# A second PSUM region for the 128x128 transposes of a transformer block's two feed-forward stages

### What is the reference?

```python
x = L0_attn_x                                   # (4, 4096, 1024) f32
x = x + 0.5 * ffn(layernorm(x), ...)
x = x + attn(layernorm(x), qK, qV, kK, kV, vK, vV, pK, pV, fK, fV)
x = x + 0.5 * ffn(layernorm(x), ...)

def ffn(x, ...):                                # base_w 1024x1024, 8 experts, rank 8
    gating = softmax(x @ router_w.T + router_b).astype(bfloat16)
    return x @ base_w.T + base_b + 2 * sum_e gating[e] * ((x @ lora_A) @ lora_B[e])

def pattention(x, K, V):                        # K, V 1024x1024 (fK, fV 4096x1024)
    return softmax(x @ K.T / 32) @ V

def attn(x, ...):                               # 16 heads of 64, causal
    h = layernorm(x)
    o = causal_sdpa(heads(pattention(h, qK, qV)), heads(pattention(h, kK, kV)),
                    heads(pattention(h, vK, vV)))
    x = pattention(merge(o), pK, pV) + x
    return pattention(layernorm(x), fK, fV) + x
```

### What was edited?

`transp_split` gets a flag `alt`. With it, the second group of four pieces of a call goes to another 512 columns of `psB` (512 to 1023), and the transposes of a group wait for what VectorE had been given before the call began and for the last subtraction that read the same region, in place of all of VectorE's work so far. Five places pass the flag: the FFN's transposes in phase A (first tile and next tile), the h3 transposes of phase A, and the FFN's transposes in the last phase (first tile and next tile). The two calls for h4 in the last phase keep the old form.

```diff
-        def transp_split(src, scol_fn, nch, dsth, dstl, dcol_fn):
-            for b0 in range(0, nch, 4):
+        pts_dv = {0: 0, 1: 0}
+
+        def transp_split(src, scol_fn, nch, dsth, dstl, dcol_fn, alt=False):
+            entry_dv = cx.val("dv")
+            for gi, b0 in enumerate(range(0, nch, 4)):
                 nb = min(4, nch - b0)
-                pts = psB[:, 1536:2048]
-                cx.wait(te, "dv", cx.val("dv"))
+                if alt and gi % 2 == 1:
+                    pts, reg = psB[:, 512:1024], 1
+                else:
+                    pts, reg = psB[:, 1536:2048], 0
+                if alt:
+                    cx.wait(te, "dv", max(entry_dv, pts_dv[reg]))
+                else:
+                    cx.wait(te, "dv", cx.val("dv"))
                 for i in range(nb):
                     c = scol_fn(b0 + i)
                     cx.inc("pe", te.matmul(pts[:, 128 * i:128 * (i + 1)], src[:, c:c + 128],
...
                     cx.inc("dv", ve.tensor_sub(dstl[:, d:d + 128],
                                                pts[:, 128 * i:128 * (i + 1)],
                                                dsth[:, d:d + 128]))
+                pts_dv[reg] = cx.val("dv")
...
             transp_split(lnbuf[0][0], lambda c: 128 * c, NCH,
-                         lnbuf[0][1], lnbuf[0][2], lambda c: 128 * c)
+                         lnbuf[0][1], lnbuf[0][2], lambda c: 128 * c, alt=True)
...
                 transp_split(o_facc, lambda c, _i=i: 1024 * _i + 128 * c, NCH,
-                             h3T_h, h3T_l, lambda c, _i=i: 512 * c + 128 * _i)
+                             h3T_h, h3T_l, lambda c, _i=i: 512 * c + 128 * _i, alt=True)
```

More of the change, by code:

```diff
@@ L367, in build @@
                     transp_split(nb, lambda c: 128 * c, NCH, nTh, nTl,
-                                 lambda c: 128 * c)
+                                 lambda c: 128 * c, alt=True)
                     dv_h1 = cx.val("dv")
```

### Where does the old version spend its time?

How to read it: one execution, slowest core, us unless ns; L and a number is a source line. 1 busy time by engine, 2 the same in 40 slices (tenths; PEclk the granted TensorE clock), 3 DMA queues, 4 the chain that set the end, 5 groups by cost and what they waited for, 6 DMA issues and landing times.

```text
span 10248.6 us, 122753 instructions; the slowest of 8 cores (10186.5 to 10248.6 us)
## 1 busy us (share of the span) xinstructions
PE 6187.9 (60%) x47560; PEld 3451.7 (34%) x47560; DVE 2213.7 (22%) x3882; ACT 1443.5 (14%) x2362; POOL 2127.8 (21%) x1811
## 2 busy tenths in 40 slices
PE   0000006866777686667756666666658869678688
PEld 0000002322333233233345556566623324333233
DVE  0000002121121212111144444444421211211212
ACT  0000002021121202111112222222210110110101
POOL 3333330201202020220233344444410000000000
PEclk9999998977888797888878888888879879889798
DMA  3444432212222221222234444455532223222221
GB/s 92 110 115 131 140 113 90 88 62 80 82 75 76 80 86 64 82 73 84 74 90 128 131 132 144 139 148 149 149 98 82 73 80 99 70 82 99 70 83 58
DMA packets 516673, 998.96 MB, mean 97 GB/s; under 512 B 86851, under 2 KB 103363, under 8 KB 514052
## 3 DMA queue, kind: packets, MB, share of 16 engines
q1 hardware_dynamic: 353028, 689.63, 20.6%
q0 software_dynamic: 84736, 157.72, 5.8%
q10 hardware_dynamic: 78336, 143.76, 4.7%
HBM read 887.79 MB, written 147.13 MB: 101 GB/s over the span
## 4 chain that ended last, share of the span: by engine, by line
PE 45%; DMA 22%; DVE 10%; issue 7%; POOL 6%; ACT 5%; SPq 3%; ACTq 1%; DVEq 0%; POOLq 0%
PE psA L172 13%; PE psA L174 13%; PE psA L173 13%; DMA wb_l<-cc_out 8%; SPq L154 3%; POOL stg_l L262 3%; DVE o_facc L644 2%; PE psB L208 2%; DMA stg_h<-fv 1%; DMA cc_out<-stg_l 1%; DMA stg_h<-fkT 1%; POOL cc_out L154 1%; PE psA L635 1%; ACT trash L183 1%; ACT trash L181 1%
## 5 line engine op out<-in xcount | busy, mean ns | idle before, releaser
L208 PE MATMUL psB<-identt,ht 128*128 128x128 f32 x448 | 105.3, 380 | 1984.5 <-DVE ht L198 1829.6
L172 PE MATMUL psA<-wa_h,wb_h 64*128 64x128 bf16 x4352 | 458.6, 238 | 502.2 <-DMA wb_l<-cc_out 437.7
L208 PEld LDWEIGHTS psB<-identt,ht 128*128 128x128 f32 x448 | 69.2, 192 | 2024.7 <-issue 2024.7
L603 PE MATMUL psB<-PT_h,wb_h 128*65 128x128 bf16 x2176 | 430.7, 235 | 259.1 <-DVE PT_l L746 191.1
L445 POOL TENSOR_TENSOR PT_l<-Pf,PT_h 128x512 bf16<-128x512 f32 x80 | 92.3, 1154 | 2227.8 <-DVE PT_h L442 2227.8
L750 POOL TENSOR_TENSOR PT_l<-stg,PT_h 128x1024 bf16<-128x1024 f32 x136 | 414.0, 3044 | 472.7 <-DVE PT_h L743 472.4
L750 POOL TENSOR_TENSOR PT_l<-o_facc,PT_h 128x1024 bf16<-128x1024 f32 x136 | 415.2, 3053 | 432.5 <-DVE PT_h L743 432.5
L172 PEld LDWEIGHTS psA<-wa_h,wb_h 64*128 64x128 bf16 x4352 | 291.2, 105 | 544.0 <-issue 543.5
L172 PE MATMUL psA<-h3T_h,wb_h 128*128 128x512 bf16 x896 | 352.3, 393 | 187.2 <-DMA wb_l<-pkT_l 65.4
L174 PE MATMUL psA<-wa_h,wb_l 64*128 64x128 bf16 x4352 | 463.4, 239 | 0.0
L173 PE MATMUL psA<-wa_l,wb_h 64*128 64x128 bf16 x4352 | 462.2, 239 | 0.0
(11 more groups left out here) (295 smaller groups left out, 15434.2 us busy)
## 6 DMA issues: line engine op xcount, KB each, us to landing
wb_l<-cc_out ACTq DMA_DIRECT2D x272, 260.0 KB, 3.7
wb_h<-cc_out SPq DMA_DIRECT2D x272, 260.0 KB
wb_l<-cc_out ACTq DMA_DIRECT2D x272, 256.0 KB, 2.9
wb_h<-cc_out SPq DMA_DIRECT2D x272, 256.0 KB
stg<-fkT SPq DMA_DIRECT2D x16, 1024.0 KB
stg<-fv SPq DMA_DIRECT2D x32, 512.0 KB
wb_h<-fkT_h SPq DMA_DIRECT2D x64, 256.0 KB
wb_l<-fkT_l SPq DMA_DIRECT2D x64, 256.0 KB
```

The costliest lines, as they stand in the source:

```text
L172: te.matmul(pap, lh, rh, start=start, stop=False, tile_position=tp)
L603: te.matmul(ob, wb_h[:, vb + 65 * h:vb + 65 * (h + 1)], PT_h[:, pc:pc + 128], start=(i == 0 and h % 4 == 0), stop=False)
```

### How fast was the old version?

| What | Value |
|---|---|
| two timed runs | 10377.19 and 10547.98 us, median 10462.59 us |
| the profiled execution: its own time / its span | 10250.12 / 10248.6 us (core 5) |
| spans of the 8 cores in it | 10186.5 to 10248.6 us, granted TensorE clock 0.869 to 0.871 |
| busy share: TensorE matmul, VectorE, ScalarE, GpSimd | 60%, 22%, 14%, 21% |
| chain that ended last, by engine | TensorE 45%, DMA 22%, VectorE 10%, issue 7%, GpSimd 6%, ScalarE 5% |
| chain that ended last, line 208 (the transposes) | 2% |

### Did it help?

Change in run time: -2.7%.

The changed kernel's timed runs have a median of 10441.88 us (11 runs, 10068.15 to 10802.23) against 10640.4 us for the kernel before (10 runs, 10331.97 to 10953.1); the ratio of comparable runs is 0.9729, with a 95% interval of 0.9635 to 0.9823. In most executions of either kernel the cores of one die or of both are held at a lower mean clock than the usual 0.87 and take longer, so the size of the change is read from executions in which all eight cores show the usual clock. None of the ten runs before came under 10331.97 us; with all cores at 0.87 the kernel before takes 10235.46 and 10237.22 us (timed later) and 10250.12 us (profiled), the changed kernel 10068.15 to 10091.70 us (five executions, the profiled one, 10079.18 us, among them; a sixth, at 0.858 to 0.867, took 10199.33 us and is left out): 10068.15 / 10237.22 = 0.984 to 10091.70 / 10235.46 = 0.986, some 1.4 to 1.6% faster.

What follows compares the result with a forecast made beforehand. The prediction took the kernel to be latency-bound where the change acts; 134 us (phase A) plus 29 us (last phase) gave 163 us off the profiled 10250 us, but the time was put at 10230 us, between 10070 and 10390.

Steps and rivals of the forecast that it cites:

- The ring on the chain: In each transposing call TensorE, ScalarE and VectorE take turns without overlap, on the chain of waits; 6.22 us per phase A call.
- What follows the transposes: In a phase A call, eight transposes (2.0 us), then only the second group's copies, subtractions and hand-overs (2.0 us): about 4.1 us.
- The last phase: At a mostly higher clock there, a call falls from 5.3 to some 3.5 us: 16 x 1.8 = 29 us.
- Nothing given back by the loads: Weight loads following the transposes are released by them and move along, so little was expected to be given back.
- The strongest way to slower: Crowded weight loads or a lower granted clock make later matmuls give back over 163 us: about 10500 us; slower by over 2%, 0.04.
- The time itself: Whole kernel: 163 us off the profiled 10250 us, yet put at 10230 us because timed runs lay above the profiled one.
- phase A's 64 calls: 32 FFN and 32 h3 calls in phase A, each 2.1 us shorter: 134 us.
- The chances: Whole kernel: faster by over 2% 0.15, within 2% 0.81, slower by over 2% 0.04.

### Why was the prediction right, and where its sizes were off?

**The cause.** Before, each call that transposes a tile ran TensorE, ScalarE and VectorE one after the other, twice: 6.22 us for two groups, because the second group's transposes waited for the first group's subtractions. With a second PSUM region the second group starts right behind the first, and a call takes 3.95 us in phase A. The stretches with these 80 calls (32 in the first FFN's blocks and 32 in the loops that transpose h3, both in phase A, and 16 in the second FFN's blocks in the last phase) lose 167 us of about 10236 us, and the rest of the kernel stays as it was, but for the prologue, which differs from one execution to the next. With the region kept but the old wait put back the kernel took 10255.82 us, none of the gain; with the overlap in 32 of the 80 calls alone (those for h3) it took 10166.15 and 10172.16 us, and those calls' stretches were shorter, by 72 us; with all eight pieces in one group, without overlap between engines, it took 10195.88 us and a call 5.42 us. So most of the gain is the overlap. In phase A it goes to the end whole; in the last phase a part of it is lost to a lower granted clock, as told below.

The Trainium skill, page "Perfetto Trace Analysis", section "Optimizing Tensor Performance", advises rotating independent matmul groups through PSUM banks so that one group's evacuation overlaps the next group's matmuls. The trace agrees with the aim, 3.95 us against 6.22; the run with rotation and the old wait, at 10255.82 us, adds that rotation without a narrower wait buys nothing.

**The ring on the chain: right.** The forecast said that no engine overlaps another in a call and that these calls lie on the chain that sets the end. Taking 2.27 us out of a call shortened the FFN blocks of phase A by 69.5 / 32 = 2.17 us and the h3 loops by 72.0 / 32 = 2.25 us per call, against 2.1 forecast.

**What follows the transposes: right in phase A, another engine in the last phase.** The forecast had all eight transposes first and then the second group's copies and subtractions, 2.0 + 2.0 us and about 4.1 for a call. In phase A that is the path: eight transposes in 1.94 us, copies in 0.79, subtractions in 0.88 and three hand-overs make 3.95 us. At the higher clock of the last phase the eight transposes take 1.09 us, and VectorE's eight subtractions, 1.67 us without a pause, set the length instead; the forecast had no path for that, but its 3.5 us for a call is close to the 3.48 measured.

**The last phase: 25.7 us for 29, close by two errors that offset each other.** The forecast took 1.8 us for each of 16 calls. Twelve calls lost 1.86 us; the other four, the first of each block, run at the lower clock and lost 2.26 us, so the calls lost 31 us. But 5.6 us net were paid back by TensorE's clock, which the forecast left out of the sum. One FFN block of the kernel before, tile by tile (stretch, its us, busy us and count of PE, PEld, DVE, ACT and POOL, granted clock, DMA share, GB/s):

```profile
8100.50:8132.31 31.81, 22.57 (x127) 10.92 (x127) 8.29 (x35) 8.94 (x27) 0.00 (x0) 0.71 0.00 1
...
8180.44:8197.71 17.27, 14.82 (x59) 5.94 (x59) 3.23 (x13) 1.76 (x4) 0.00 (x0) 0.90 0.08 31
```

The same first and last tile in the changed kernel:

```profile
7953.24:7980.21 26.97, 21.43 (x127) 10.94 (x127) 8.15 (x35) 8.81 (x27) 0.00 (x0) 0.75 0.00 1
...
8024.61:8043.80 19.19, 16.75 (x59) 6.30 (x59) 3.23 (x13) 1.76 (x4) 0.00 (x0) 0.77 0.07 28
```

The last tile holds none of the changed calls and the same matmuls (59 records), yet takes 1.92 us longer at a mean granted clock of 0.77 in place of 0.90. Over all cores and blocks it is 17.2 before and 19.2 after, 4 x 2.0 = 8 us in all; the tiles ahead of it, at a somewhat higher clock than before, gained some 2 us more than their calls lost.

**Nothing given back by the loads: right.** The other stretches together moved by 4 us, and with the overlap in the h3 calls alone the kernel took 67 us less where those calls lost 72, within what executions differ by.

**The strongest way to slower, crowded loads or a lower clock after shorter pauses, with about 10500 us: did not come about.** The clock did give back, but 8 us in the last tiles, not hundreds. It can take the whole of a small gain, though: with all eight pieces in one group the last phase's 16 calls lost 12 us, and its FFN blocks took 390.2 us against 388.4 before.

**The time itself: the base was wrong.** The forecast took 163 us off, which is the 167 us that the traces show, but it put the time at 10230 us because the two timed runs before lay above the profiled one. The profiled run was the better base: by the measured times above the kernel before takes 10235 to 10250 us, and 10250 - 163 = 10087 us would have met the 10068 to 10092 us measured. The sum itself is near by luck in part: phase A's 64 calls gave 141.5 us against 134, the last phase 25.7 against 29. The range of 10070 to 10390 us holds most of these at its very low end; the median of all eleven timed runs, 10441.88 us, lies above it.

**The chances.** Within 2% had 0.81. The ratio of the first timing, 0.9729 with an interval of 0.9635 to 0.9823, does not decide between that and faster by over 2%; the times compared above say 1.4 to 1.6%.

### What carries over to other kernels?

Where the chain of waits shows a short loop of engines taking turns (here 1.10, 0.80 and 0.90 us, twice), a second buffer pays only together with a wait that names the last reader of that buffer instead of all work so far; then count the calls on the chain. The new length is not the slowest engine's part alone: in phase A it is TensorE's eight transposes (1.94 us) and one group's copies and subtractions behind them, in the last phase the first group's transposes and copies and then VectorE's eight subtractions (1.67 us). Price such a change from the chain's rows, and check the sum stretch by stretch on all cores, since the whole time of this kernel wanders by more than the change is worth. Where a part of the chain waits less, look at the granted clock of the stretches behind it before counting the whole gain. As the base of a forecast the profiled execution served better here than the median of two timed runs.

### What did the runs show of the hardware that was not expected?

A stretch without any change became slower because the ones before it became shorter: the last tile of each FFN block in the last phase went from 17.2 to 19.2 us, in both profiled executions of the changed kernel. It took 19.2 us too when the eight pieces went as one group (calls shorter by some 0.76 us there), and 17.3 us with the overlap in phase A's h3 calls alone, where the last phase is unchanged; a line of that kernel (core 3):

```profile
8235.70:8252.99 17.29, 14.84 (x59) 5.92 (x59) 3.24 (x14) 1.77 (x4) 0.00 (x0) 0.89 0.08 31
```

So it is the shorter calls ahead of it that do this. In the changed kernel the tile's first 5.39 us, after a stretch in which TensorE had waited on and off, ran at a mean granted clock of 0.52, then 6.00 us at 1.00, and in the last 7.80 us the mean was 0.76, as the windows of the changed kernel show:

```profile
8024.61:8030.00 5.39, 5.26 (x13) 1.87 (x14) 1.73 (x11) 1.49 (x3) 0.00 (x0) 0.52 0.26 100
8030.00:8036.00 6.00, 6.00 (x29) 2.74 (x28) 0.00 (x0) 0.00 (x0) 0.00 (x0) 1.00 0.00 0
8036.00:8043.80 7.80, 5.49 (x20) 1.69 (x17) 1.50 (x2) 0.27 (x1) 0.00 (x0) 0.76 0.00 0
```

Here 0.5 is the level of 1.2 GHz and 1.0 that of 2.4 GHz. In the kernel before, the lower level ended earlier in the tile (mean 0.68 over its first 5.56 us) and hardly came back before its end (0.99 over its last 6.21 us):

```profile
8180.44:8186.00 5.56, 5.43 (x18) 2.20 (x19) 1.73 (x11) 1.48 (x3) 0.00 (x0) 0.68 0.25 97
...
8191.50:8197.71 6.21, 3.90 (x17) 1.29 (x15) 1.51 (x2) 0.27 (x1) 0.00 (x0) 0.99 0.00 0
```

What places the changes of level was not tried.

Transposes follow the clock: four of them took 1.10 us at a granted clock of 0.50 in phase A and 0.64 us at 1.00 in the last phase, as these windows of the kernel before show:

```profile
1614.58:1615.68 1.10, 1.09 (x4) 0.69 (x4) 0.00 (x0) 0.00 (x0) 0.00 (x0) 0.50 0.00 0
8124.23:8124.87 0.64, 0.63 (x4) 0.39 (x4) 0.00 (x0) 0.00 (x0) 0.00 (x0) 1.00 0.00 0
```

The Trainium skill, page "TensorE: Matmul & The Clock Gate", Part 4, says that the full clock does not engage for transposes; here float32 transposes behind a run of matmuls did run at it, so the measurement decides. Whether transposes alone would bring the full clock on, no run here shows.
